# Tanh attention: the output projection made transposed and for two batches at once; masked cross attention: x turned in the values' bank half a batch early, the other projections at two places of each step, three buffers of v

**Profiler page.** One profiled execution on the slowest core, in us unless ns is written; L12 is line 12 of the kernel. 1 busy time (PEld: TensorE's weight loads), 2 busy tenths in 40 slices (PEclk: granted clock), 3 DMA queues, 4 the chain that ended last, 5 costly groups with the idle time before them and its releaser, 6 DMA issues. The chain is left out here.

```text
span 3614.9 us, 69105 instructions
## 1 busy us (share of the span) xinstructions
PE 2963.2 (82%) x22352; PEld 1872.9 (52%) x22352; DVE 2344.4 (65%) x10199; ACT 2043.9 (57%) x6419; POOL 1436.6 (40%) x2200
## 2 busy tenths in 40 slices
PE   8999996899999963588886688888888888699992
PEld 4555553566666642244443354445445444466992
DVE  2444444566666669466663999999999999431212
ACT  3233331566666640377773798988899998421110
POOL 0222222355555545455562444444444544220005
PEclk9999998899999986688885788988988898689996
DMA  2000001111111101100001000000000000142993
GB/s 71 17 21 17 17 12 43 35 38 44 38 42 38 44 28 37 45 24 22 25 23 44 15 22 19 23 22 19 22 19 22 19 22 15 64 185 72 336 333 101
DMA packets 106146, 185.56 MB, mean 51 GB/s; under 512 B 10734, under 2 KB 89070, under 8 KB 100526
## 3 DMA queue, kind: packets, MB, share of 16 engines
q1 hardware_dynamic: 97614, 169.20, 14.1%
q0 software_dynamic: 2400, 6.56, 0.5%
q10 hardware_dynamic: 5760, 5.25, 0.4%
HBM read 143.35 MB, written 37.62 MB: 50 GB/s over the span
## 5 line engine op out<-in xcount | busy, mean ns | idle before, releaser
L3064 DVE MAX8 sa_cand<-sa_s 128x8 f32<-128x45 f32 (+3 forms) x3328 | 399.8, 190 | 33.2 <-ACT sa_s L2910 33.2
L700 POOL TENSOR_SCALAR ca_p<-ca_p,ca_rec 100x361 f32<-100x361 f32 x512 | 284.1, 574 | 328.3 <-DVE ca_rec L978 328.3
L880 ACT ACTIVATE ca_p<-ca_sm,ca_nb 100x361 f32<-100x361 f32 x512 | 301.8, 591 | 190.7 <-DVE ca_nb L964 182.7
L2669 POOL TENSOR_SCALAR sa_s<-sa_s,sa_unit,sa_nu 128x361 f32<-128x361 f32 (+1 forms) x416 | 261.4, 644 | 204.3 <-DVE sa_nu L3156 204.3
L2793 PE MATMUL sa_tr<-sa_ident,sa_s 128*128 128x128 f32 (+3 forms) x1248 | 232.0, 307 | 111.8 <-ACT sa_pT L2944 97.6
L964 DVE CUSTOM_DVE_ANT_0 ca_sm<-ca_sc,ca_mb 100x361 f32<-100x361 f32 x512 | 251.9, 525 | 53.7 <-PE ca_sc L787 53.7
L2926 ACT ACTIVATE sa_spare_a<-sa_s,sa_nu 128x361 bf16<-128x361 f32 (+1 forms) x416 | 247.2, 595 | 56.0 <-DVE sa_nu L3158 55.8
L2918 ACT ACTIVATE sa_s<-sa_s,sa_nt 128x361 f32<-128x361 f32 (+1 forms) x416 | 248.1, 608 | 22.2 <-DVE sa_nt L3117 22.1
L2793 PEld LDWEIGHTS sa_tr<-sa_ident,sa_s 128*128 128x128 f32 (+3 forms) x1248 | 166.4, 162 | 181.4 <-ACT sa_pT L2944 126.5
L2659 POOL TENSOR_TENSOR sa_over<-sa_cand,sa_tc 128x280 f32<-128x280 f32 (+3 forms) x128 | 99.4, 776 | 402.8 <-DVE sa_tc L3083 265.1
L286 POOL TENSOR_SCALAR_AFFINE_SELECT ta_pT<-ta_pT 100x400 f32<-100x400 f32 x128 | 66.5, 543 | 464.7 <-ACT ta_pT L442 464.7
(11 more groups left out here) (308 smaller groups left out, 7320.3 us busy)
## 6 DMA issues: line engine op xcount, KB each, us to landing
me_we<-m_experts SPq DMA_DIRECT2D x40, 1024.0 KB, 7.5
me_wd<-m_experts SPq DMA_DIRECT2D x40, 512.0 KB
ca_cTs<-cT SPq DMA_DIRECT2D x32, 361.0 KB
sa_cTs<-cT SPq DMA_DIRECT2D x32, 361.0 KB
rows_in<-me_zeros SPq DMA_DIRECT2D x1, 7168.0 KB
ea_xe<-rows_in SPq DMA_DIRECT2D x40, 128.0 KB
rows_out<-ea_ye ACTq DMA_DIRECT2D x40, 128.0 KB, 7.4
ca_ms<-mask SPq DMA_DIRECT2D x32, 141.0 KB
```

Source lines behind the costliest of these rows:

```text
L700: ins = pool.tensor_scalar(p[:, r, j, :], p[:, r, j, :], rec[:, r, j:j + 1], 1.0, ALU.mult, ALU.mult)
L880: act.activation(p[:, r, j, :], sm[:, r % 2, j, :], ACT.Exp, bias=nb[:, r % 2, j:j + 1], scale=-1.0, accum_out=den[:, r, j:j + 1]).then_in ...
L2669: pool.tensor_scalar(s[0:rows, u, i, :], s[0:rows, u, i, :], unit[0:rows, :], nu2[0:rows, i:i + 1], ALU.mult, ALU.add).then_inc(p_done.sem, 1)
L3064: ins = dve.max(cand[0:rows, i, q, :], s[0:rows, u, i, PART[q]:PART[q + 1]])
```

**Old kernel.**

| | us |
|---|---|
| median of three executions | 3619.7 |
| lowest, highest | 3614.86, 3621.28 |
| the profiled execution: its own time | 3616.59 |
| the profiled execution: span in the trace | 3614.9 |

**Computes.**

```python
# tanh attention, 16 heads of 64
q, k, v = (tanh(states @ W + bias) for W, bias in ((Wq, bq), (Wk, bk), (Wv, bv)))
alpha = softmax(where(causal, q @ k.T / sqrt(64), min))
x = layernorm(x + tanh((alpha @ v) @ Wo + bo))
# masked cross attention, 16 heads of 16; context (32, 361, 256)
q = x @ Wq.T;  k = context @ Wk.T;  v = context @ Wv.T
attn = softmax(where(mask == 0, -1e10, q @ k.T) / sqrt(16))
x = layernorm(x + (attn @ v) @ Wo.T + bo)
```

**Patch.** In the tanh attention the output projection is made for two batches at once and transposed: wo is now the weights, the turned results of both batches (200 columns) stream through it, and the two halves k of the model's columns are placed apart in the order. ScalarE adds the bias and takes tanh straight from PSUM, TensorE turns the result back (`turn_out`), and VectorE's addition of the bias is gone. The denominators are a function of their own, behind the values of the first half and behind a further projection in the second half. z, the residual and the statistics have four buffers.

In the masked cross attention the turned x goes to free columns of the bank of the values (`ov`), at the end of step 0, and is copied out at the start of step 1. The other projections are placed right behind the scores or behind the second transpose, q last, and their copies are moved to match. v has three buffers for two.

```diff
-        oT = a.sb("oT", [P, 2, PAIRS, S])
-        ypre = a.sb("ypre", [S, 2, D])
...
+        oT = a.sb("oT", [P, 2, PAIRS, 2 * S])
+        yT = a.sb("yT", [P, KD, 2 * S])
...
+
+            def denominators(n, t):
+
                 if n == 0 and t == 0:
-                    pe.wait_ge(setup, 2)
+                    pe.wait_ge(setup, 4)
                 pe.wait_ge(*rec_done.at(n, t))
                 for e in range(2):
                     mm = pe.matmul(den[HD * e:HD * e + HD, 0:HALF * S], ones[0:S, :],
                                    pT[:, n % 2, HALF * t:HALF * t + HALF, e, :], start=True, stop=True)
                 mm.then_inc(ov_done.sem, 1)
...
-            def project_out(n):
-                if n == 0:
+            def project_out(m, k):
+
+                if m == 0 and k == 0:
                     pe.wait_ge(wo_in, 16)
-                pe.wait_ge(*o_done.at(n, 2))
-                pe.wait_ge(*ypre_done.at(n, 0))
+                if k == 0:
+                    pe.wait_ge(*o_done.at(2 * m + 1, 2))
+                    pe.wait_ge(*z_done.at(2 * m, 0))
                 for c in range(PAIRS):
-                    mm = pe.matmul(yo[0:S, 0:D], oT[:, n % 2, c, :], wo[:, c, :], start=(c == 0), stop=(c == PAIRS - 1))
+                    mm = pe.matmul(yo[:, 2 * S * k:2 * S * (k + 1)], wo[:, c, k * P:(k + 1) * P], oT[:, m % 2, c, :],
+                                   start=(c == 0), stop=(c == PAIRS - 1))
                 mm.then_inc(yo_done.sem, 1)
+
+            def turn_out(m):
+
+                pe.wait_ge(*y_done.at(m, KD))
+                for i in range(2):
+                    for k in range(KD):
+                        mm = pe.transpose(yo[0:S, D * i + P * k:D * i + P * (k + 1)], yT[:, k, S * i:S * (i + 1)], ident[:, :])
+                    mm.then_inc(yt_done.sem, 1)
...
                     scores(n + 1, 0)
+                if n >= 2 and n % 2 == 0:
+                    project_out(n // 2 - 1, 1)
                 if here:
                     values(n, 0)
+                    denominators(n, 0)
                 if far:
                     project_qk(g, 4 * u)
                 if here:
                     values(n, 1)
                 if far:
                     project_qk(g, 4 * u + 1)
+                if here:
+                    denominators(n, 1)
...
+                if n >= 2 and n % 2 == 0:
+                    turn_out(n // 2 - 1)
+                if here and n % 2:
+                    project_out(n // 2, 0)
+            project_out(B // 2 - 1, 1)
+            turn_out(B // 2 - 1)
...
+            def tanh_y(m, k):
+                if m == 0 and k == 0:
+                    act.wait_ge(bo_in, 16)
+                act.wait_ge(*yt_done.at(m, 0))
+                act.wait_ge(*yo_done.at(m, KD))
+                act.activation(yT[:, k, :], yo[:, 2 * S * k:2 * S * (k + 1)], ACT.Tanh,
+                               bias=bos[:, k:k + 1]).then_inc(y_done.sem, 1)
...
+                if n >= 2 and n % 2 == 0:
+                    tanh_y(n // 2 - 1, 0)
+                    tanh_y(n // 2 - 1, 1)
                 if far:
                     tanh_qk(g, 4 * u)
-                if n >= 1:
-                    tanh_y(n - 1)
...
                 if t == 0:
-                    dve.wait_ge(*yo_done.at(n, -1))
+                    dve.wait_ge(*yo_done.at(n // 2, -2))
...
                 dve.wait_ge(*rec_done.at(n, t + 1))
-                dve.tensor_tensor(oT[:, n % 2, HALF * t:HALF * t + HALF, :].rearrange("p c s -> p (c s)"),
-                                  ov[t][:, 0:HALF * S], rec[:, t, :], ALU.mult).then_inc(o_done.sem, 1)
-
-            def add_bias(n):
-                if n == 0:
-                    dve.wait_ge(bo_in, 16)
-                dve.wait_ge(*yo_done.at(n, 1))
-                dve.tensor_tensor(ypre[:, n % 2, :], yo[0:S, 0:D], bos[0:S, :], ALU.add).then_inc(ypre_done.sem, 1)
+                dve.tensor_tensor(oT[:, n // 2 % 2, HALF * t:HALF * t + HALF, S * (n % 2):S * (n % 2 + 1)],
+                                  ov[t][:, 0:HALF * S].rearrange("p (c s) -> p c s", s=S),
+                                  rec[:, t, :].rearrange("p (c s) -> p c s", s=S), ALU.mult).then_inc(o_done.sem, 1)
             def output(n):
-                u = n % 2
-                dve.wait_ge(*x_in[u].at(n // 2, 1))
-                dve.wait_ge(*xn_done.at(n, -1))
-                dve.wait_ge(*y_done.at(n, 1))
-                dve.tensor_tensor(z[:, u, :], ypre[:, u, :], xs[:, u, :], ALU.add).then_inc(z_done.sem, 1)
+                u = n % DEEP
+                dve.wait_ge(*x_in[u].at(n // DEEP, 1))
+                dve.wait_ge(*xn_done.at(n, 1 - DEEP))
+                dve.wait_ge(*yt_done.at(n // 2, 2))
+                dve.tensor_tensor(z[:, u, :], yo[0:S, D * (n % 2):D * (n % 2 + 1)], xs[:, u, :], ALU.add).then_inc(z_done.sem, 1)
...
-                if n >= 1:
-                    output(n - 1)
+                if n >= 3 and n % 2:
+                    output(n - 3)
+                    output(n - 2)
...
-                add_bias(n)
+            output(B - 2)
             output(B - 1)
...
+    VB = 3
+    XC = slice(256, 256 + KD * S)
...
-        vm = a.sb("vm", [P, 2, NK, H, 2 * HD])
+        vm = a.sb("vm", [P, VB, NK, H, 2 * HD])
...
             def turn_x(m, u):
                 n = 2 * m + u
                 pe.wait_ge(*xq_in[u].at(m, 1))
-                pe.wait_ge(*z_done.at(n, -2))
-                pe.wait_ge(*v_done.at(n, 0))
                 for k in range(KD):
-                    mm = pe.transpose(proj[:, k * S:(k + 1) * S], xq[:, u, k * P:(k + 1) * P], ident[0:S, 0:S])
-                mm.then_inc(proj_done.sem, 1)
+                    mm = pe.transpose(ov[:, XC.start + k * S:XC.start + (k + 1) * S], xq[:, u, k * P:(k + 1) * P],
+                                      ident[0:S, 0:S])
+                mm.then_inc(xtr_done.sem, 1)
             def project_q(m, u):
                 n = 2 * m + u
                 pe.wait_ge(*xT_done.at(n, 1))
+                pe.wait_ge(*v_done.at(n, 3))
                 for c in range(KD):
                     for k in range(KD):
                         mm = pe.matmul(proj[:, c * S:(c + 1) * S], wq[:, k, c * P:(c + 1) * P], xT[:, k * S:(k + 1) * S],
                 n = 2 * m + u
                 if c == 0:
                     pe.wait_ge(*cT_in[u].at(m, 1))
-                    pe.wait_ge(*qm_done.at(n, 1))
+                    pe.wait_ge(*z_done.at(n, -2))
...
-            def values(m, u, r):
+            def values(m, u, r, turned):
                 n = 2 * m + u
                 c, e = r // 2, r % 2
                 if r == 0:
                     pe.wait_ge(*v_done.at(n, 3))
                     pe.wait_ge(*oT_done.at(n, 0))
+                if r == 2:
+                    pe.wait_ge(*xT_done.at(turned + 1, 0))
...
-                                       vm[0:kn, u, t, h, :], pT[0:kn, r % 2, t, j * S:(j + 1) * S],
+                                       vm[0:kn, n % VB, t, h, :], pT[0:kn, r % 2, t, j * S:(j + 1) * S],
...
                 pe.wait_ge(*oT_done.at(n, 1))
                 pe.wait_ge(*z_done.at(n, 0))
                 if ahead:
-                    pe.wait_ge(*v_done.at(n + 2, 3))
+                    pe.wait_ge(*qm_done.at(n + 2, 1))
...
                 for r in range(4):
+                    turning = (r >= 2 and here) or (r < 2 and behind)
+                    weighing = (r == 3 and here) or (r < 3 and behind)
                     if here:
                         scores(m, u, r)
-                    turning = (r >= 2 and here) or (r < 2 and behind)
-                    weighing = (r == 3 and here) or (r < 3 and behind)
+                    if ahead:
+                        (lambda: project_k(*following, 0), lambda: project_k(*following, 1),
+                         lambda: project_v(*following, 1), lambda: project_q(*following))[r]()
                     if turning:
                         turn(*lag(m, u, r, 2), 0)
                     if weighing:
-                        values(*lag(m, u, r, 3))
-                    if ahead:
-                        (lambda: turn_x(*following), lambda: project_k(*following, 0),
-                         lambda: project_v(*following, 0), lambda: project_v(*following, 2))[r]()
+                        values(*lag(m, u, r, 3), 2 * following[0] + following[1] if ahead else B - 1)
                     if turning:
                         turn(*lag(m, u, r, 2), 1)
-                    if ahead and r < 3:
-                        (lambda: project_q(*following), lambda: project_k(*following, 1),
-                         lambda: project_v(*following, 1))[r]()
+                    if ahead and r == 1:
+                        project_v(*following, 0)
+                    if ahead and r == 2:
+                        project_v(*following, 2)
                     if behind and r == 3:
                         project_out(*prev(m, u), ahead)
                     if turning:
```

(122 more changed lines are left out.)

**Forecast.** The prediction took TensorE to bound the changed stretches; 22 us from the tanh attention plus 42 us from the cross attention made 64 us, from 3619.7 to about 3556 us, range 3534 to 3590.

**After the run.** New time over old: 0.9751, so faster.

The changed kernel takes 3528.46 us (median of 4; 3524.79 to 3530.19), the kernel before 3618.26 us (median of 4 here, of 3 in the table above). The ratio is 0.9751 with a 95% interval of 0.9734 to 0.9768: 90 us, or 2.5%, faster. The forecast was 3556 us, 3534 to 3590.

What follows compares the result with a forecast made beforehand.

Steps and rivals of the forecast that it cites:

- TensorE bounds both stages: Steady stretches: TensorE busy 538.87 of 560 us in the tanh attention, 596.95 of 660 us in the masked cross attention.
- 42 of the 63 us of idle time in the cross attention: Masked cross attention: 42 of TensorE's 63 us idle expected to go, the rest becoming short waits for queued copies.
- the forecast's list: Cross attention, TensorE's named waits: copy of the turned x 29.9 us, first half of K 11.0, V 9.2.
- The strongest counter-case: Cross attention: copies behind maxima and exponentials add 0.7 us waiting at 128 steps, 90 us, ending near 3645 us; slower 0.03.
- The tanh attention: Whole tanh attention: net gain of 22 us, from 21 - 12 + 17 - 4.
- the output projection: Tanh attention: with wo as weights, 0.19 us a record, 97 us instead of 118.2, 21 less.
- the new transposes: Tanh attention: 64 new transposes at about 0.19 us each add 12 us.
- the wait of the denominators for the reciprocal: Tanh attention: with a projection put ahead of the denominators, about 17 of 23.3 us of waiting goes.
- the end, where the last pair is finished together: Tanh attention: finishing the last pair together lengthens the tail by an estimated 4 us.

**Why the prediction was right in direction and too small.**

**Main cause.** The kernel became 90 us faster mainly because TensorE, which sets the pace of the masked cross attention, no longer stops there four times a batch for copies out of one shared PSUM bank. This stage gave 79 of the 90 us: with its change alone the kernel took 3538.53 us against 3618.08. Over 31 of its 32 batches TensorE's idle time fell by 52 us, from 64.0 to 12.1, and the busy time that the profile books for it by 21.8 us more, from 574.9 to 553.1, for the same matmuls. The first batch, with the start of the stage, gave the other 5.3 us.

**That TensorE bounds both stages** was right. In the 31 batches it is busy 553.1 of 565.2 us after the change, at a granted clock of 1.00; ScalarE has 403 us of work there and VectorE 431, so neither has become the bound.

**That 42 of the 63 us of idle time in the cross attention would go, the rest turning into new waits, and that this is all the stage gives,** was the step that failed: the stage gave 79 us. Two terms were mis-sized. First, 52 of the 64 us went: the waits for the turned x (26.3 us in the 31 batches), K (10.1), V (7.0) and for V's copy ahead of the output projection (9.5, a wait that the forecast's list lacks) all vanished, and the new order left one notable wait, 4.6 us for the turned probabilities. That is 0.15 us a batch; putting the copies behind maxima and exponentials cost no more. Between one projection and the next, which is the time that a copy has, there is now at least a set of transposes with the values, or one with the next step's scores.

Second, TensorE's busy time was taken as fixed, so that the idle time was all that could be gained; it fell by 21.8 us. One reason is that a stop costs more than its idle time: the last matmuls before it end with nothing on top of them, the first ones behind it can be slower, and the profile books both as busy. This was shown by a run with one stop more in each step, in which TensorE waits only for its own transposes: 124 stops added 28.5 us, of which 20.8 us are booked as busy. The other reason is the order, read from the timelines and not tested by itself: without any stop before or after, the first set of transposes of a step took 0.50 us to the next start behind the scores and 0.44 us behind a projection, and a piece of V 0.97 us behind the values and 0.88 us behind transposes. Place by place about half of the fall lies where the stops had been and half where only the order changed; no run parts them.

The Trainium skill says, on its page "Perfetto Trace Analysis" (section "Identifying the Most-Contended Engine"), that TensorE's matmul busy share is no good measure of how near a kernel is to its roofline, because pipelined instructions look smaller in the trace. The traces agree that busy time is no fixed measure of the work: the same matmuls were booked for 574.9 us and then for 553.1 at the same clock; that they look smaller no run here shows. The Trainium skill's page "TensorE: Matmul & The Clock Gate" (section "Step-by-step: what each phase is for") says that the drain of a matmul overlaps the fill of the next, and that a single isolated one can't hide its drain. The runs fit this: four transposes take 0.40 us to the next start with a projection right behind them, and 0.62 us with an empty stop between; how much of the 0.22 us is the drain no run shows.

**Which part of the change in the cross attention matters** was left open between the early x and the two places of the projections in each step, behind the scores and behind the second of three sets of transposes. With x turned right before q instead of half a batch ahead, the kernel lost 17 us; with the first projection of each step moved back behind the values, and the copies moved along, it lost 54 us, in three stops a batch. So both parts matter. Which one gave more is not shown: neither run restores the old order, as the late x cost 12.4 us of waiting in its run and 26.3 us in the kernel before, where the other three waits had 26.6 us together; and with the place moved back the wait ahead of the output projection took 17.4 us, for 9.5 in the kernel before. With the place moved back and the copies left where the change put them the kernel lost 79 us, as the third set of transposes waited longer for copies in the wrong order (15.3 us): places and copies are one design. What three buffers of v do by themselves was not tried, since with two buffers the copy of V's first piece would have to wait for values that come, in TensorE's order, behind V's second piece, which itself waits for that copy.

**The strongest counter-case**, 0.7 us of new waits in each of 128 steps for copies queued behind maxima and exponentials, did not come: TensorE was idle for 12.1 us in 31 batches, 0.1 us a step.

**The tanh attention** was forecast at 22 us and gave 12.7; this miss hid a part of the one in the cross attention. Its matmuls were right in size: the output projection fell from 118.2 to 96.1 us (97 forecast), the new transposes took 9.6 (12 forecast), and TensorE's busy time in the whole stage fell by 7.3 us, from 576.0 to 568.7, where the forecast implied 9. The step that failed here is the wait of the denominators for the reciprocal, which was to lose 17 of 23.3 us and lost 12.6. 27 of its 32 stops, 0.47 us each on average, went to nothing; the other five, of 2.14 us each, stand in the last batches, where no projection is left to put ahead, and stayed as they were, 10.7 us in all. The forecast took a share of the total without looking at how it was spread. New short waits for K and V took back some of the gain, and so did the end, where the last pair is finished together: from the last normalised values to the end of the stage it takes 19.2 us for 14.1, 5 us more (4 forecast). TensorE's idle time in the stage fell by 5.4 us in all, from 45.0 to 39.6, where the forecast implied 13.

**What to carry to other kernels.**

When an engine that sets the pace stops for a result of its own that another engine must copy, price the stop as its idle time plus the ends of the work before it and the slower start behind it. On TensorE the profile books that second part as busy, here 0.24 us beside 0.06 us of idle time for a stop put where there was none, so removing stops can gain more than the idle time shown. Give each pass through a shared PSUM bank a place with as much other work behind it as its copy needs, and move the copies on the other engines along with it: with projections at their old place and the copies in the new order the kernel lost 79 us, and 54 us with the copies moved back too. Before taking a share of a wait's total, look at how it is spread: five long ones at the end of a loop don't go with the many short ones.

**What was not expected of the hardware.**

A stop of TensorE in which it waits for nothing but its own last matmul cost 0.30 us in this stream of fp32 matmuls at a granted clock of 1.00, 0.06 us of it shown as idle: the transposes ahead of it took 0.62 us to the next start for 0.40, and the piece of V behind it 0.95 for 0.87. Over all 124 added stops it was 0.23 us on average, as a quarter of them fell where TensorE stopped already. And a matmul's time depends on what ran before it, without any wait: a piece of V with 128 keys took 0.97 us from start to next start behind values or scores, and 0.88 us behind transposes.
